# Keeping x0, node_b and the output by columns of the nodes in a two-layer graph kernel

### What does this kernel compute?

```python
h = relu(layernorm(x))
def conv(v, eps, W, b):                 # W: 3 layers of 128x128
    a = adj @ v
    t = a + (1 + eps) * a
    for i in range(3): t = relu(t @ W[i].T + b[i])
    return t
x = x + concat(conv(h, eps1, W1, b1), conv(x2, eps2, W2, b2)) @ Wm.T + bm     # "x0" from here on
h = relu(layernorm(x))
node = h @ W1b                                        # 4096 x 16
y = einsum('nk,nkf->nf', node, einsum('nc,kcf->nkf', h, W2b))
out = x + relu(adj @ y + node @ b)                    # node @ b is "node_b"
```

### Which lines change?

`x0_new`, `x0`, `node_b`, their copies in DRAM and the output hold features on partitions and nodes along columns. The merge becomes six fp32r matmuls (a split of the merge weights and of the third layer's result goes with it), its bias is added with the residual from a transposed copy of `x`, and four transposes put x0's rows into a bank, from which statistics and normalizing read. `node_b` is an exact product of its own. The results of the second pass are not turned back. For the last block node_b + x0 is added into the accumulator by two matmuls with the identity, and one maximum against x0 per half finishes it. At the start, x's first group is loaded by itself, then x2's first group with the first `adj` tile; ten warming matmuls become eight.

```diff
-FIRST_PASS = {"mlp": (1, 2, 3), "merge": 5, "residual": 5, "root": 6, "scale": 7, "normalize": 7, "turn": 8, "aux": 9, ...}
-SECOND_PASS = {"mlp": (3, 5, 7), "merge": 8, "residual": 9, "root": 10, "scale": 10, "normalize": 12, "turn": 14, "aux": 16, "pair": lambda n: 17 + n * 2}
+FIRST_PASS = {"mlp": (1, 2, 3), "merge": 5, "residual": 5, "rows": 6, "root": 6, "scale": 7, "normalize": 7, "turn": 8, "aux": 9, ...}
+SECOND_PASS = {"mlp": (3, 5, 7), "merge": 9, "residual": 9, "rows": 10, "root": 11, "scale": 11, "normalize": 13, "turn": 15, "aux": 17, "pair": lambda n: 18 + n * 2}
...
-    WARM = 10
+    WARM = 8
...
+            sp.dma_start(first_x, x[:, 0:TILES, :]).then_inc(first_x_in, 16)
             sp.dma_start(adj_raw[:, FIRST_SLOT, :], first).then_inc(first_in, 16)
-            load_chunk(0, 0)
+            sp.dma_start(adj_raw[:, 0, BLOCK:2 * BLOCK], adj_t[0, 0][:, BLOCK:2 * BLOCK]).then_inc(raw_full[0], 16)
             load_chunk(0, 1)
...
@@ scalar
-                take_act((acc_h, acc_x2)[br][:], br, ACT.Copy, scale=rows[:, D + br:D + br + 1])
+                nc.scalar.activation(act_f32[:, br, :], (acc_h, acc_x2)[br][:], ACT.Copy,
+                                     scale=eps[:, br:br + 1]).then_inc(act_f32_ready[br], 1)
+                sc.wait_ge(act_f32_ready[br], b * (LAYERS + 1) + 1)
+                nc.scalar.activation(act_hi[:, br, :], act_f32[:, br, :], ACT.Copy).then_inc(act_hi_ready[br], 1)
...
-            def take_accy(acc, parity, chunks):
-                sc.wait_ge(chunk_used, chunks)
-                nc.scalar.activation(act_f32[:, parity, :], acc[:], ACT.Copy).then_inc(accy_out, 1)
...
@@ vector
-                nc.vector.tensor_tensor(x0_new[:], merged[:].rearrange("p (t d) -> p t d", t=TILES),
-                                        y[:, bass.ds(b * TILES, TILES), :], ALU.add).then_inc(x0_ready, 1)
-                ve.wait_ge(x0_ready, b + 1)
-                row_halves(lambda j: x0_new[:, j, :], slice(0, TILES)).then_inc(ln_step, 1)
+                nc.vector.scalar_tensor_tensor(x0_new[:], merged[:], small[:, at:at + 1],
+                                               y[:, bass.ds(b * TILES, TILES), :].rearrange("p t d -> p (t d)"),
+                                               ALU.add, ALU.add).then_inc(x0_ready, 1)
+
+            def x0_moments(b):
+                ve.wait_ge(rows_done, b + 1)
+                row_halves(lambda j: x0_rows[:, j * D:(j + 1) * D], slice(0, TILES)).then_inc(ln_step, 1)
                 row_moments(b + len(BATCHES), slice(0, TILES))
...
             def finish_half(b, parity, half):
-                ve.wait_ge(back_done, b + 1 + half)
...
-                nc.vector.tensor_tensor(biased_y[:, own, :], ... node_b[:, t, :], ALU.add).then_inc(biased, 1)
...
-                nc.vector.scalar_tensor_tensor(out_buf[parity][:, own, :], biased_y[:, own, :], 0.0, x0[:, t, :],
-                                               ALU.max, ALU.add).then_inc(out_ready, 1)
+                ve.wait_ge(chunk_used, 2 * BLOCKS * CHUNKS)
...
+                nc.vector.tensor_tensor(out_buf[parity][:, own], acc_y[parity][:, own], x0[:, cols_of(b)][:, own],
+                                        ALU.max).then_inc(out_ready, 1)
...
@@ tensor
             def merge(b):
...
-                for j in range(TILES):
-                    cols = slice(j * P, (j + 1) * P)
-                    for br in range(BRANCHES):
-                        done = nc.tensor.matmul(merged[:, cols], act_f32[:, br, cols], wm[:, br * D:(br + 1) * D],
-                                                start=(br == 0), stop=(br == BRANCHES - 1))
+                for br in range(BRANCHES):
+                    w = slice(br * D, (br + 1) * D)
+                    pe.wait_ge(act_hi_ready[br], (b + 1) * (LAYERS + 1))
+                    nc.tensor.matmul(merged[:], wm_hi[:, w], act_hi[:, br, :], start=(br == 0), stop=False)
+                    nc.tensor.matmul(merged[:], wm_lo[:, w], act_hi[:, br, :], start=False, stop=False)
+                    pe.wait_ge(act_lo_ready[br], (b + 1) * (LAYERS + 1))
+                    done = nc.tensor.matmul(merged[:], wm_hi[:, w], act_lo[:, br, :], start=False,
+                                            stop=(br == BRANCHES - 1))
                 done.then_inc(merge_done, 1)
+
+            def rows_of_x0(b):
+                pe.wait_ge(x0_ready, b + 1)
+                for j in range(TILES):
+                    cols = slice(j * P, (j + 1) * P)
+                    done = nc.tensor.transpose(x0_rows[:, cols], x0_new[:, cols], ident[:])
+                done.then_inc(rows_done, 1)
...
             def aux(b):
                 pe.wait_ge(h2t_f32_ready, b + 1)
                 for j in range(TILES):
-                    at = (j % 2) * AUX
-                    done = nc.tensor.matmul(mlp_acc[j // 2][:, at:at + AUX], h2t_f32[:, j * P:(j + 1) * P], aux_w[:],
-                                            start=True, stop=True)
+                    done = nc.tensor.matmul(node_acc[:, j * K:(j + 1) * K], h2t_f32[:, j * P:(j + 1) * P],
+                                            small[:, 0:K], start=True, stop=True)
+                done.then_inc(node_done, 1)
+                pe.wait_ge(h2t_lo_ready, b + 1)
+                exact(node_b_acc[:], w1b_hi[:], w1b_lo[:], h2t_hi[:], h2t_lo[:], start=True,
+                      stop=True).then_inc(node_b_done, 1)
...
-            def turn_back(b, parity):
...
-                for j in range(TILES):
-                    cols = slice(j * P, (j + 1) * P)
-                    done = nc.tensor.transpose(out_acc[parity][:, cols], act_f32[:, parity, cols], ident[:])
-                done.then_inc(back_done, 1)
...
+                if b == BLOCKS - 1:
+                    pe.wait_ge(ident_r_ready, 1)
+                    pe.wait_ge(joined_lo_ready, 1)
+                    nc.tensor.matmul(acc_y[1][:], ident_r[:], h2t_hi[:], start=True, stop=False)
+                    nc.tensor.matmul(acc_y[1][:], ident_r[:], h2t_lo[:], start=False, stop=False)
```

More of the change, by code:

```diff
@@ L23 @@
 LN_STEPS = 8
-FIRST_PASS = {"mlp": (1, 2, 3), "merge": 5, "residual": 5, "root": 6, "scale": 7, "normalize": 7, "turn": 8, "aux": 9, "pair": lambda n: 10 + n // 3}
-SECOND_PASS = {"mlp": (3, 5, 7), "merge": 8, "residual": 9, "root": 10, "scale": 10, "normalize": 12, "turn": 14, "aux": 16, "pair": lambda n: 17 + n * 2}
+FIRST_PASS = {"mlp": (1, 2, 3), "merge": 5, "residual": 5, "rows": 6, "root": 6, "scale": 7, "normalize": 7, "turn": 8, "aux": 9, "pair": lambda n: 10 + n // 3}
+SECOND_PASS = {"mlp": (3, 5, 7), "merge": 9, "residual": 9, "rows": 10, "root": 11, "scale": 11, "normalize": 13, "turn": 15, "aux": 17, "pair": lambda n: 18 + n * 2}
 OPEN = 4
@@ L36, in plan, with two_layer_graph_kernel @@
     return by_chunk
-def two_layer_graph_kernel(nc, first, x, adj_t, x2, square_w, merge_w, small_w, basis_w, row_w, pair_w, out):
+def two_layer_graph_kernel(nc, first, x, x_t, adj_t, x2, square_w, merge_w, small_w, basis_w, row_w, pair_w, out):
     N = x.shape[1] * P
@@ L46, in two_layer_graph_kernel @@
     BANKS = TILES * QUARTERS
-    AUX = D + K
     PAIRS = BLOCKS // 2
@@ L93, in tiles_of, with cols_of @@
         return slice(g * TILES, (g + 1) * TILES)
+    def cols_of(g):
+        return slice(g * BLOCK, (g + 1) * BLOCK)
     def x2_loads(g):
@@ L113, in two_layer_graph_kernel @@
         y = sb("y", [P, NODE_TILES, D])
-        aux_w = sb("aux_w", [P, AUX])
-        small = sb("small", [P, K + BRANCHES * LAYERS])
+        w1b_hi = sb("w1b_hi", [P, D], F32R)
+        w1b_lo = sb("w1b_lo", [P, D], F32R)
+        small = sb("small", [P, K + BRANCHES * LAYERS + 1])
         basis = sb("basis", [K, D + P])
-        rows = sb("rows", [P, D + BRANCHES])
+        eps = sb("eps", [P, BRANCHES])
         ident = sb("ident", [P, P])
+        ident_r = sb("ident_r", [P, P], F32R)
         ln_eps = sb("ln_eps", [P, 1])
@@ L154, in two_layer_graph_kernel @@
         out_buf = [x0_new, normed]
-        normed_x = [normed, x0_new]
+        normed_x = [buf[:].rearrange("p (t d) -> p t d", t=TILES) for buf in (normed, x0_new)]
         def long_ring(c):
@@ L166, in two_layer_graph_kernel @@
         x2_raw = staged
-        first_x2, first_x = (adj_raw[:, FIRST_SLOT, n * BLOCK:(n + 1) * BLOCK].rearrange("p (t d) -> p t d", t=TILES)
-                             for n in range(2))
+        first_x2, first_x = (adj_raw[:, slot, 0:BLOCK].rearrange("p (t d) -> p t d", t=TILES)
+                             for slot in (FIRST_SLOT, 0))
+        first_tile = adj_raw[:, FIRST_SLOT, BLOCK:2 * BLOCK]
         late_psums = [staged[:, n, :].rearrange("p (k f) -> p k f", k=QK) for n in range(2)]
@@ L216, in two_layer_graph_kernel @@
         square_lo_ready = sem("square_lo_ready")
-        aux_w_ready = sem("aux_w_ready")
+        w1b_hi_ready = sem("w1b_hi_ready")
+        w1b_lo_ready = sem("w1b_lo_ready")
+        wm_hi_ready = sem("wm_hi_ready")
+        wm_lo_ready = sem("wm_lo_ready")
```

(125 more changed lines are left out.)

190 lines of the change are left out of this document (88 added, 102 removed).

### What does the profiler show before the change?

One profiled execution on the slowest core, in us unless ns is written; L12 is line 12 of the kernel. 1 busy time (PEld: TensorE's weight loads), 2 busy tenths in 40 slices (PEclk: granted clock), 3 DMA queues, 4 the chain that ended last, 5 costly groups with the idle time before them and its releaser, 6 DMA issues.

```text
span 687.0 us, 9978 instructions
## 1 busy us (share of the span) xinstructions
PE 680.7 (99%) x3094; PEld 560.9 (82%) x3094; DVE 556.9 (81%) x1079; ACT 390.8 (57%) x536; POOL 13.8 (2%) x35
## 2 busy tenths in 40 slices
PE   8999999999999999999999999999999999999997
PEld 5788888888888888888888888888888888888885
DVE  6986679569866966886697679679988999999996
ACT  5887433641653364245427433753886767777774
POOL 0100000000000000000000000000001000000000
PEclk9999999999999999999999999999999999999999
DMA  8995443453345245434524543595689989999961
GB/s 331 397 368 180 164 150 116 165 179 115 122 154 182 92 153 161 144 120 155 183 95 149 171 146 111 176 295 170 218 318 413 336 308 326 412 409 410 409 265 31
DMA packets 47546, 151.15 MB, mean 220 GB/s; under 512 B 5104, under 2 KB 9360, under 8 KB 47520
## 3 DMA queue, kind: packets, MB, share of 16 engines
q1 hardware_dynamic: 46144, 146.56, 59.9%
q0 software_dynamic: 1376, 4.29, 1.7%
HBM read 144.54 MB, written 6.29 MB: 220 GB/s over the span
## 4 chain that ended last, share of the span: by engine, by line
PE 98%; DMA 1%; DVE 0%; ACT 0%; issue 0%; SPq 0%; ACTq 0%; DVEq 0%
PE bank L949 29%; PE bank L951 29%; PE bank L950 29%; PE bank L1005 2%; PE bank L1044 2%; PE bank L994 2%; PE bank L992 2%; PE bank L991 2%; PE bank L1019 1%; DMA adj_raw<-adj_t 1%; PE bank L1012 1%; PE bank L1106 0%; DVE node_b_new L934 0%; DVE normed L939 0%; ACT act_f L441 0%; ACT act_hi L443 0%
## 5 line engine op out<-in xcount | busy, mean ns | idle before, releaser
L651 DVE TENSOR_TENSOR adj_lo<-adj_raw,adj_hi 128x1024 fp32r<-128x1024 f32 x220 | 264.6, 1221 | 42.1 <-ACT adj_hi L427 39.2
L427 ACT ACTIVATE adj_hi<-adj_raw 128x1024 fp32r<-128x1024 f32 x188 | 198.0, 1063 | 156.2 <-PE bank L951 154.0
L949 PE MATMUL bank<-adj_hi,h_hi 128*128 128x512 f32 x504 | 199.3, 396 | 0.1
L951 PE MATMUL bank<-adj_hi,h_lo 128*128 128x512 f32 x504 | 196.3, 390 | 0.0
L950 PE MATMUL bank<-adj_lo,h_hi 128*128 128x512 f32 x504 | 196.2, 389 | 0.0
L951 PEld LDWEIGHTS bank<-adj_hi,h_lo 128*128 128x128 f32 x504 | 94.6, 188 | 20.0
L949 PEld LDWEIGHTS bank<-adj_hi,h_hi 128*128 128x128 f32 x504 | 94.7, 188 | 19.6 <-ACT act_hi L443 0.5
L950 PEld LDWEIGHTS bank<-adj_lo,h_hi 128*128 128x128 f32 x504 | 94.7, 188 | 18.5
L949 PE MATMUL bank<-adj_hi,x_hi 128*128 128x512 f32 x248 | 97.0, 391 | 0.0
L951 PE MATMUL bank<-adj_hi,x_lo 128*128 128x512 f32 x248 | 96.5, 389 | 0.0
L950 PE MATMUL bank<-adj_lo,x_hi 128*128 128x512 f32 x248 | 96.5, 389 | 0.0
(11 more groups left out here) (114 smaller groups left out, 572.5 us busy)
## 6 DMA issues: line engine op xcount, KB each, us to landing
adj_raw<-adj_t SPq DMA_DIRECT2D x224, 512.0 KB, 4.4
more_raw<-adj_t SPq DMA_DIRECT2D x32, 512.0 KB, 9.2
x_kept<-x_new POOLq DMA_DIRECT2D x8, 256.0 KB, 2.8
node_b_kept<-node_b_new POOLq DMA_DIRECT2D x8, 256.0 KB, 3.2
x<-x_kept SPq DMA_DIRECT2D x8, 256.0 KB, 4.0
node_b<-node_b_kept SPq DMA_DIRECT2D x8, 256.0 KB, 5.2
staged<-x SPq DMA_DIRECT2D x7, 256.0 KB, 10.1
y<-x SPq DMA_DIRECT2D x3, 512.0 KB, 11.3
```

Of the source, the lines that this page charges most:

```text
L427: nc.scalar.activation(adj_hi[:, c % RING, :], adj_raw[:, c % RAW_RING, :], ACT.Copy).then_inc(hi_ready, 1)
L651: nc.vector.tensor_tensor(adj_lo[:, c % RING, :], adj_raw[:, c % RAW_RING, :] if raw is None else raw, adj_hi[:, c % RING, :].bitcast(F32) ...
L949: nc.tensor.matmul(acc, hi, right_hi, start=start, stop=False)
L951: return nc.tensor.matmul(acc, lo, right_hi, start=False, stop=stop)
```

### What were the times without the change?

| | |
|---|---|
| time, median of 3 runs | 688.87 us (688.64 to 689.28) |
| profiled execution's own time | 688.68 us |
| its span | 687.0 us |
| TensorE (PE) busy | 680.7 us, 99% |
| VectorE (DVE) busy | 556.9 us, 81% |
| ScalarE (ACT) busy | 390.8 us, 57% |
| chain that ended last | PE 98%, DMA 1% |
| granted TensorE clock | 0.998 of full speed |
| HBM traffic | 150.8 MB, mean 220 GB/s |

### What did the forecast say?

TensorE was taken to bound the kernel, by its work and its waits: 688.9 - 2.6 for work + 6.3 for waits, near 692.5, stated as 692.0 since some slips may be absorbed; range 686.0 to 695.5 us.

### What happened to the run time?

New time over old: 1.0238, so slower.

The changed kernel took 705.04 us (704.86 to 706.43, 4 runs), the kernel before beside it 688.97 (688.64 to 689.28). The ratio is 1.0238, with a 95% interval of 1.0225 to 1.025: slower by 16 us, where 3 were forecast.

What follows compares the result with a forecast made beforehand.

Steps and rivals of the forecast that it cites:

- TensorE bounds the kernel: Everywhere but at the two ends: TensorE makes up 98% of the chain that ended last, idle for about nothing between.
- the wait ahead of the turn: First-pass blocks: normalizing ends near 146.4 while TensorE arrives at 145.6; 0.9 us in each of seven blocks, +6.3 us.
- a 512-column product costs one start interval, 0.23 us: TensorE's stream of 512-column products: each costs 0.23 us, the price used for the six exact merge products (1.36 us).
- the aux products: Products giving node and node_b: three exact ones (0.68 us) and eight 16-column records at 0.08 each; +0.3 a block, +2.4 us.
- The merge by six products of 512 columns: Merge in each block: 1.36 us instead of 1.8 for 16 half-products, 0.43 less, times eight blocks: -3.4 us.
- Four transposes: Turning x0 in each block: adds four transposes at 0.44 us per block, +3.5 us.
- The end: Last stretch of the kernel: copy, turn and one of two DVE operations per half leave the path, -1.9 us.
- A leaner start: Start of the kernel: should give 0.5 us.
- no wait was forecast in the last block: Last block: its slots were shifted, so no wait of TensorE was seen there.
- joining: Last block: the two matmuls adding node_b + x0 into the accumulator add 0.45 us.
- the removed turns: Turning back of results: seven turn_back calls go, -3.1 us.
- The rival named in the forecast: ScalarE and DVE make up the slip before the turn, no wait appears: 686.3 us; faster by over 0.2% given 0.27.

### Why was the prediction wrong?

The changed kernel took 705.0 us against 689.0 before; 692.0 had been forecast, with 686.0 to 695.5 as its range. The direction was right, the size was not. Of the 16.1 us, 7.7 come from TensorE waiting ahead of the turn (the transposes of the normalized rows) and some 5.7 from its 512-column products starting further apart, of which a 64-byte unused tile gave 4.4 back. Most of the rest is dearer aux products (those that give node and node_b).

**What bounds it.** The forecast said that TensorE bounds the kernel, so its work and its waits are all that counts. That held: every loss below is one or the other.

**The main cause, foreseen but too small: the wait ahead of the turn.** The forecast said that the new transposes of x0 delay the statistics, that ScalarE's root and DVE's next adj_lo slip with them, and that normalizing ends 0.9 us after TensorE needs it; 6.3 us in seven blocks. The trace shows 6.2 us of idle time in seven waits, by just that chain: against the merge, normalizing starts 1.8 to 1.9 later than before and takes 1.37 us instead of 1.12, now reading a PSUM bank. With the turn moved one chunk later the waits vanished and the kernel took 697.1 us, 8.0 less. Of that, 7.7 belong to the seven blocks (block 0 to block 7 took 449.1 us, then 441.3). A hole costs more than its idle time: it also swallows the 0.16 us by which two matmuls overlap in the records, and the transposes behind it take 0.06 more. The rest came from the start.

**The step that failed: "a 512-column product costs one start interval, 0.23 us".** It was taken for a constant of the kernel, and new or resized tiles for something that costs no time. In the changed kernel the interval is 229.5 ns instead of 226.8 through the first pass (60 to 500 us), because the tiles from act_f32 on, x2's among them, moved by 448 bytes against adj and h, which is 192 modulo 256. Over 14 to 600 us it is 229.3 against 226.9; some 2,400 products by 2.4 ns are 5.7 us. A 64-byte unused tile, which puts the difference back to a multiple of 256, brought 227.1 ns and 700.7 us, 4.4 less; the waits ahead of the turn and those behind 500 us, which grew by 0.4 and 0.6 us, took part of the rest. With that tile and the later turn, 692.3 us were measured, 12.7 less. In the kernel before, the tiles from x2's on moved by 64 or 128 bytes cost 10.4 and 9.7 us; moved by 256, or all tiles of the kernel moved alike by 64, they cost nothing (689.0 and 688.8). Hence it is the relative place modulo 256 bytes. How it costs time was not shown. A clash between TensorE's two reads, of the stationary and of the moving operand, would be one way; but products of h with adj, whose tiles had not moved against each other, start 230 ns apart as well (227.0 before), so it would have to be carried over from one product to later ones.

The Trainium skill, "TensorE: Matmul & The Clock Gate", section "Step-by-step: what each phase is for", says that TensorE has two independent read ports and that "Loading the next tile's weights doesn't steal SBUF read bandwidth from the running matmul." The runs here neither bear that out nor refute it, as none separates the two reads. They show that the place of the tiles alone moved the distance of float32r products from 226.8 to 231.9 ns.

**The second miss, a term mis-sized: the aux products.** The 16-column records were put at 0.08 us each, a figure that no row or run shows, and the whole at +2.4 us. They start 0.112 apart, as 128-column ones do. Aux took 1.59 us a block against 0.98 before: +4.9 in eight blocks. Issuing the 16-column products twice cost 7.3 us for 64 records, 0.114 each.

The Trainium skill, "TensorE: Matmul & The Clock Gate", section "LDWEIGHTS (loading the stationary operand)", puts a weight load at P / 1.2 ns, P being its columns; for 128 that is an estimate of 107 ns. The measured 112 to 114 ns from record to record lie near it. That the weight load is what sets them was not tested.

**What held.** The merge by six products of 512 columns takes 1.37 us instead of 1.79, where 0.43 less was said. Four transposes take 0.45, as forecast. The end is 1.9 us shorter, as forecast.

**Two small ones.** A leaner start was to give 0.5 us; TensorE's first product with adj started at 6.14 us instead of 5.92, having waited 1.0 for the load that holds x2's first group, now behind x's, and at 26.6 us it waited 0.7 for an adj_lo. And no wait was forecast in the last block, where TensorE waited 0.5 for x0 ahead of the transposes; a further 0.6, for an adj_lo, came at 620 us in the second pass, behind a late load of adj.

**The account.** 688.97, + 7.7 for the turn's holes, + 4.4 for the placement, + 3.4 for the rest (what the kernel with the 64-byte tile and the later turn still costs), is 704.5; 705.04 was measured. In those 3.4, the steps make +1.0: aux +4.9, transposes +3.6, merge -3.4, joining +0.45, the removed turns -3.1, the end -1.9, the start +0.5. The waits for x0 in the last block and for an adj_lo in the second pass add 1.3, and a distance of 227.2 ns instead of 226.9 between products, mostly uneven starts behind the small matmuls, some 0.7. The 0.4 that is left no run took apart. The rival named in the forecast, that the slip is made up before the turn and 686.3 us come out, did not happen: even with the tile and the later turn the kernel is slower than before, by 0.6%.

### What carries over to other kernels?

On a kernel bound by a stream of float32r matmuls, write down where each operand's tile starts modulo 256 bytes before and after an edit, and keep the differences between tiles; a tile that grows by a few bytes can cost more than the work it saves. When a step is put into a chain that crosses engines, count what the engines do in between in program order, and compare with the slack at the next place where the bounding engine joins: one us of slack was used up, and moving that place by one chunk gave it back. Price small float32 matmuls by the record (0.112 us here, up to 128 columns), not by their columns.

### What did the runs show of the hardware?

- The distance between starts of 512-column float32r matmuls depends on the relative place of tiles modulo 256 bytes: 226.8 ns at a difference of 0, 229.5 at 192, 231.6 at 64, 231.9 at 128, at a granted clock of 1.00 each time. Why 192 costs less than 64 was not found; in the changed kernel other tiles had moved along.
- Products whose own two tiles kept their places slow down among the others: those of h with adj from 227.0 to 230.3 ns when x2's tiles, and those behind them, moved by 64 bytes.
- A float32 record with 128 weight columns costs 0.112 to 0.114 us whether 16 or 128 columns stream through it, and 0.122 with 144.
- DVE's normalizing of four tiles took 1.37 us reading PSUM, against 1.12 from SBUF; the four statistics took 0.89 against 0.87.
- Behind small matmuls (transposes, float32 products) the next products start unevenly, 224 to 236 ns apart: two of them, or some eight out of the next ten, and then evenly again. In the kernel before the long form came behind every second turn, in the changed one with the 64-byte tile and the later turn behind nearly every group of them.
